# Row numbers for the marking of edges: from PSUM to SBUF, and the marking ahead of the queries' clamp

## The chip, the cores and the metric

The kernel runs on one core of one Trainium2 chip. The metric is the time of one execution on the device in microseconds. Five engines work side by side, each with its own list of instructions, and wait for one another by semaphores: TensorE (PE, with weight loads as PEld), VectorE (DVE), ScalarE (ACT), GpSimd (POOL) and SyncE (SP). On-chip data lies in SBUF, matmul results in PSUM.

## The reference

A graph layer on 6250 nodes with 256 features and 100,000 edges sorted by destination, a linear attention over the same nodes, and a slice attention behind both:

```python
xn = _layernorm(x, axis=-1)
# edges: att = softmax over each destination's edges of leaky_relu(a1[row] + a2[col])
v = jax.nn.leaky_relu(a1[row] + a2[col], negative_slope=LEAKY_SLOPE)
m = jax.ops.segment_max(v, row, num_segments=n)
ev = jnp.exp(v - m[row])
s = jax.ops.segment_sum(ev, row, num_segments=n)
att = ev / s[row]
out = jax.ops.segment_sum(att[:, None] * h[col], row, num_segments=n)
...
x = x + _L0_gnn_ref(xn, edge_index, ...) + _L0_mix_ref(xn[None], ...)[0]
x = x + _L0_ffn_ref(_layernorm(x, axis=-1)[None], ...)[0]
```

`_L0_mix_ref` is attention with the feature map elu + 1 in 8 heads. `_L0_ffn_ref` gives each node softmax weights over 64 slices in each of 8 heads, forms slice tokens, lets them attend to each other and spreads them back.

## The kernel before, in words

The nodes are cut into T = 50 tiles of R = 125 rows. The first stage (to about 420 us) normalises the tiles, computes the table of node features h with the two attention scalars (`node_table`, in HBM, TW = 258 numbers a row), and sorts the edges into groups that belong to one tile each; GpSimd scatters those groups to HBM (line 337) while VectorE makes one-hot arrays in 16 bit (lines 739, 741 and 745).

The second stage goes through work items. An item is Q = 17 columns of 128 edges of one tile; this input makes 50 of them. For each item:

- SyncE loads `item`: for each edge the number of its source node and the number of its row in the tile.
- GpSimd (`gather`, line 1037) fetches the table rows of the source nodes, one indirect DMA (line 1045) a column, 17 an item. The node numbers, which are the DMA's offsets, are read from `item` in SBUF. The parts are 8 and 9 columns, with a tiny addition (line 1043) ahead of each. The target `Gt` has U = 3 buffers, so GpSimd may run up to three items ahead.
- VectorE (`mark_rows`, line 1546) turns the row numbers of an item into a one-hot array `O`: the cast in line 1550 makes 16-bit numbers, and line 1553 compares each with `row_id`, the numbers 1 to 126. Both inputs are repeated by their access pattern. `row_id` is made in SBUF as `row_id_made` and, before the loop, copied into a spare part of PSUM bank 3 (line 1402), from where the comparison reads it.
- VectorE subtracts (`scores`, line 1565, part 0 and part 1, each behind the landing of its part of the gathers); ScalarE scales `O` with the scores (line 1264), VectorE takes the largest in each row (line 1572).
- TensorE turns `O`, spreads row values to edges, VectorE clamps the exponents (`exponents`, 1602 to 1611), ScalarE takes the exponential (1317), VectorE weighs `O` (`weigh`, line 1617), and TensorE sums the gathered rows with it (line 1116).
- Beside this run the linear attention of the tile (`query_below` 1456, `query_feature` 1464, `mix_in` 1478, `scale_q` 1470) and the slice weights (`soft_below`, `soft_divide` in line 1536, and others).

The order of the work is written out by hand: each engine has a function `step` that lists what it does for item i and, ahead, for item i + 1. On VectorE it is in line 1620. `maxima` (1574 to 1597) ends with line 1596.

The third stage computes the attention among slices and the output of all tiles, from about 1570 us to the end.

Of the kernel before, what the change touches and what calls it, by code (L numbers as in the profile page):

```python
# [5 lines left out]
F32 = mybir.dt.float32  # L6
I32 = mybir.dt.int32
BF16 = mybir.dt.bfloat16
# [9 lines left out]
RP = 126  # L18
# [60 lines left out]
def bass_gps(nc, x, src, dst, gnn_W, gnn_b, gnn_wa1, gnn_ba1, gnn_wa2, gnn_ba2,  # L79
# [3 lines left out]
    with ctx:  # L83
# [8 lines left out]
        bank = [psum[:, 512 * i:512 * (i + 1)] for i in range(8)]  # L92
# [15 lines left out]
        iota_r = keep.take(128, 128)  # L108
# [25 lines left out]
        with ExitStack() as _:  # L134
            a = Arena(rest, rest_at, REST_W)
# [767 lines left out]
        a = Arena(rest, rest_at, MIX_AT)  # L903
# [8 lines left out]
        with ExitStack() as _:  # L912
# [26 lines left out]
            local = a.take(128, Q, 2, dtype=BF16)  # L939
            row_id_made = a.take(128, RP, dtype=BF16)  # L940
            most = a.take(128, R)
# [18 lines left out]
            bT, bMost, bAgg, bSum, bF = (0, 1, 2), 3, 4, 5, 7  # L960
            bMix = bT[2]
            row_id_words = bank[bMost][:, 256:256 + RP // 2]
            row_id = row_id_words.bitcast(BF16)
            xn_in = a.take(128, U, DC, R)
# [25 lines left out]
            with nc.Block() as block:  # L990
# [359 lines left out]
                def _(dve):  # L1350
# [19 lines left out]
                    dve.memset(left, 0.0).then_inc(s_turned, NG)  # L1370
                    dve.tensor_copy(row_id_made, iota_r[:, 1:RP + 1]).then_inc(s_fin, 1)
                    dve.tensor_scalar(base, A12[:, :, 1], a2min[0:R], None, ALU.add).then_inc(s_base, 1)
# [28 lines left out]
                    dve.wait_ge(fw_psum, 2)  # L1401
                    dve.tensor_copy(row_id_words, row_id_made.bitcast(F32)).then_inc(s_base, 1)
                    dve.wait_ge(s_base, 6)

# [46 lines left out]
                    def query_below(m):  # L1451

                        dve.wait_ge(q_psum, U + m)
                        dve.wait_ge(q_made, DC * (m - 1))
                        for c in range(DC):
                            dve.tensor_scalar(q_exp[:, c, :], bank[bAgg][:, Q_AT + c * R:Q_AT + (c + 1) * R], bq[:, c:c + 1],
                                              0.0, ALU.add, ALU.min).then_inc(q_low, 1)
# [162 lines left out]
                    def step(i, u, k, ahead, tile=None):  # L1620
                        v, kv = (u + 1) % U, k + 1 if u == U - 1 else k
                        if tile is None:
                            tile = tile_of(i)
                        following = maxima(i)
                        query_below(i + 1)
                        mix_in(i, tile)
                        exponents(i, u)
                        if ahead:
                            mark_rows(i + 1, v, kv)
                            scores(i + 1, v, kv, 0)  # L1630
# [220 lines left out]
```

## Time and profile before

| | |
|---|---|
| median of 3 runs | 1709.47 us (1706.76 to 1715.13) |
| the profiled execution | 1706.76 us, its span 1704.7 us |
| PE, VectorE, ScalarE, GpSimd busy | 1391.3, 1346.2, 665.0, 1096.7 us |
| gathers (line 1045) | 850, 820.0 us busy, mean 965 ns |
| marking (line 1553) | 50, 1273 ns each |
| granted TensorE clock | 0.914 of full speed |

The span runs from the first to the last instruction of the profiled execution. A row of the timeline gives the start in us from the start of the span, the duration in us, engine, line and operation, what is written and read (`rest` and `big` are the two large SBUF arrays in which nearly all tiles lie, `psum` is PSUM), partitions x elements, and in brackets the idle time of the engine ahead of it and what ended it. "issue" there means that nothing in the profile was waited for. A row of a line gives minimum, median and maximum duration in ns.

### The profile page before, as it was taken

How to read it: one execution, taken by the hardware profiler on the slowest of the kernel's cores; microseconds unless marked ns; L12 is line 12 of the kernel's file. 1: busy time of each engine (PE TensorE's matmuls, PEld its weight loads, DVE VectorE, ACT ScalarE, POOL GpSimd, SP SyncE). 2: the span in 40 equal slices, each digit the busy share in tenths (PEclk: the TensorE clock that was granted, in tenths of full speed). 3: DMA queues.
4: the chain of work that ended last, by engine and by line, in shares of the span. 5: the costliest groups of instructions: out<-in, count | busy, mean ns of one | idle time of the engine just before them, and what ended most of it. 6: DMA issues, size and time to landing. Idle time of an engine off the chain costs nothing. (4 is left out here: it accounts for less than half of the span.)

```text
span 1704.7 us, 27654 instructions
## 1 busy us (share of the span) xinstructions
PE 1391.3 (82%) x8473; PEld 1102.2 (65%) x8473; DVE 1346.2 (79%) x4034; ACT 665.0 (39%) x1867; POOL 1096.7 (64%) x1196
## 2 busy tenths in 40 slices
PE   5449889885588888889888888888888888886799
PEld 3237777774466676767767666666666666664587
DVE  8798999996388888887888878888888887883244
ACT  0014344332155545454554545455545444441000
POOL 0027888886777777777777777777777777730000
PEclk9669999998599999998998999998999998998599
DMA  9801111111444444444444444444444444521722
GB/s 89 156 5 55 49 47 52 47 51 41 113 121 128 125 124 123 124 124 124 123 125 120 127 120 125 123 122 123 122 120 122 123 125 122 149 62 45 281 75 73
DMA packets 118355, 180.11 MB, mean 106 GB/s; under 512 B 41727, under 2 KB 90238, under 8 KB 118207
## 3 DMA queue, kind: packets, MB, share of 16 engines
q0 software_dynamic: 44384, 113.26, 26.0%
q1 hardware_dynamic: 62735, 45.22, 12.3%
q10 hardware_dynamic: 11088, 19.87, 3.2%
q8 instruction: 67, 1.10, 0.3%
q14 instruction: 81, 0.66, 0.1%
HBM read 142.98 MB, written 35.29 MB: 105 GB/s over the span
## 5 line engine op out<-in xcount | busy, mean ns | idle before, releaser
L1045 POOL DMA_INDIRECT big<-node_table,rest x850 | 820.0, 965 | 245.5 <-issue 232.1
L1116 PE MATMUL psum<-big 128*125 128x257 f32 x1700 | 432.9, 412 | 72.8 <-DVE big L1617 72.8
L1116 PEld LDWEIGHTS psum<-big 128*125 128x125 f32 x1700 | 339.9, 205 | 137.4 <-DVE big L1617 79.7
L1264 ACT ACTIVATE rest<-big,rest 128x125 f32<-128x125 bf16 x850 | 268.4, 490 | 159.3 <-DVE rest L1565 158.2
L337 POOL DMA_INDIRECT edge_groups<-rest x112 | 141.7, 1265 | 80.3 <-DVE rest L760 52.6
L1617 DVE TENSOR_SCALAR big<-big,rest 128x125 f32<-128x125 bf16 x850 | 172.3, 296 | 0.0
L1572 DVE TENSOR_REDUCE rest<-rest 128x125 f32<-128x2125 f32 x50 | 118.3, 2367 | 32.1 <-ACT rest L1264 32.1
L1255 ACT COPY big<-psum 125x1024 bf16<-125x1024 bf16 x150 | 103.8, 763 | 38.2 <-PE psum L1093 38.2
L1151 PE MATMUL psum<-big 125*128 125x256 f32 x416 | 101.1, 387 | 0.0
L1137 PE MATMUL psum<-rest,big 128*125 128x512 f32 x208 | 99.7, 601 | 0.0
L1761 PE MATMUL psum<-rest,big 128*125 128x256 f32 x400 | 88.7, 384 | 2.0 <-DVE rest L1814 2.0
L1169 PEld LDWEIGHTS psum<-rest 128*125 128x125 f32 x200 | 25.9, 188 | 93.2 <-DVE rest L1464 92.9
L1761 PEld LDWEIGHTS psum<-rest,big 128*125 128x125 f32 x400 | 75.9, 190 | 15.2 <-DVE rest L1814 2.8
L1151 PEld LDWEIGHTS psum<-big 125*128 125x128 f32 x416 | 76.6, 194 | 9.0
L1144 PE MATMUL psum<-rest,big 125*128 125x126 f32 x416 | 60.4, 290 | 25.9 <-DVE big L1536 25.9
L1144 PEld LDWEIGHTS psum<-rest,big 125*128 125x128 f32 x416 | 52.6, 198 | 39.9 <-DVE big L1536 38.0
L745 DVE TENSOR_TENSOR rest<-rest,big 128x1792 f16<-128x1792 f16 x56 | 76.5, 1406 | 0.0
L349 POOL TENSOR_TENSOR big<-big 125x256 f32<-125x256 f32 x50 | 47.5, 950 | 39.6 <-ACT big L589 35.0
L1169 PE MATMUL psum<-rest 128*125 128x8 f32 x200 | 30.0, 258 | 51.7 <-DVE rest L1464 51.7
L586 ACT ACTIVATE big<-psum 125x256 f32<-125x256 f32 x50 | 19.2, 384 | 130.9 <-PE psum L489 130.9
L432 PE MATMUL psum<-rest 128*128 128x128 f16 x784 | 56.1, 233 | 13.3 <-DVE rest L745 13.3
L415 PE MATMUL psum<-big,rest 128*128 128x350 f16 x112 | 38.3, 342 | 33.0 <-DVE rest L709 31.8
(391 smaller groups left out, 2723.6 us busy)
## 6 DMA issues: line engine op xcount, KB each, us to landing
big<-node_table,rest POOLq DMA_INDIRECT x850, 2.9
slice_weights<-rest ACTq DMA_DIRECT2D x52, 252.0 KB, 3.0
big<-slice_weights ACTq DMA_DIRECT2D x25, 252.0 KB, 7.6
big<-slice_weights SPq DMA_DIRECT2D x25, 252.0 KB, 7.7
node_table<-big SPq DMA_DIRECT2D x50, 126.0 KB
normalised_turned<-big SPq DMA_DIRECT2D x50, 125.0 KB, 2.3
rest<-normalised_turned SPq DMA_DIRECT2D x50, 125.0 KB, 2.4
out_dram<-rest SPq DMA_DIRECT2D x50, 125.0 KB
```

Source lines behind the costliest of these rows:

```text
L337: pool.indirect_dma_start(groups, bass.IndirectOffsetOnAxis(ap=slot_buf[:, u, c:c + 1], axis=0), edge_buf[:, u, c * GS:(c + 1) * GS, :].re ...
L745: dve.tensor_tensor(twos(moved[:, h, :, 64 * f:64 * (f + 1)]), twos(pos_hot), pairs(of[:, at, :], HW, 64), ALU.mult).then_inc(moved_made, 1)
L1045: pool.indirect_dma_start(Gt[:, u, q * TW:(q + 1) * TW], None, table, bass.IndirectOffsetOnAxis(ap=item[:, u, 2 * q:2 * q + 1], axis=0)).t ...
L1116: mm = pe.matmul(bank[bAgg][0:R, 0:D + 1], P[:, u, q, :], Gt[:, u, q * TW:q * TW + D + 1], start=q == 0, stop=q == Q - 1)
L1137: mm = pe.matmul(bank[bF][0:R, :], yT[:, c, :], WL[:, c, :], start=False, stop=c == DC - 1)
L1144: mm = pe.matmul(bank[bF][:, c * RP:(c + 1) * RP], L[:, c * 128:(c + 1) * 128], ident_one, start=True, stop=True)
L1151: mm = pe.matmul(bank[bSum + c // 2][:, (c % 2) * D:(c % 2 + 1) * D], L[:, c * 128:(c + 1) * 128], y[:, u, :], start=False, stop=False, sk ...
L1255: act.copy(own_T[:, g * 1024:g * 1024 + w], bank[bT[g]][0:R].bitcast(BF16)[:, 0:w]).then_inc(s_turned, 1)
L1264: act.activation(V[:, :, q], O[:, u, q, 0:R], ACT.Copy, scale=score[:, u, q:q + 1]).then_inc(s_v, 1)
L1572: dve.tensor_reduce(most, V, AX, ALU.max).then_inc(s_most, 1)
L1617: dve.tensor_scalar(P[:, u, q, :], O[:, u, q, 0:R], weight[:, q:q + 1], None, ALU.mult).then_inc(s_w, 1)
L1761: mm = pe.matmul(bank[t % 4][0:R, 0:D], SW[:, t, c, 0:R], M2[:, c, :], start=c == 0, stop=c == IC - 1)
```

## The change

`row_id` stays in SBUF: the copy into PSUM and its wait are gone, and the comparison reads it where it was made. In VectorE's `step`, `mark_rows` of the next item stands ahead of `query_below` and no longer behind `exponents`. The two calls of `mark_rows` have the same arguments; the one ahead of the loop stays where it was.

```diff
@@ -937,7 +937,7 @@
             item = a.take(128, U, Q * 2, dtype=I32)
             score = a.take(128, U, Q)
             local = a.take(128, Q, 2, dtype=BF16)
-            row_id_made = a.take(128, RP, dtype=BF16)
+            row_id = a.take(128, RP, dtype=BF16)
             most = a.take(128, R)
             Wsl, bx, bsl, temp = a.take(G, G), a.take(G, FH), a.take(128, G), a.take(128, FH)
             fw_in, fw_psum, fw_done = sem("fw_in"), sem("fw_psum"), sem("fw_done")
@@ -959,8 +959,6 @@
             assert NG == 3
             bT, bMost, bAgg, bSum, bF = (0, 1, 2), 3, 4, 5, 7
             bMix = bT[2]
-            row_id_words = bank[bMost][:, 256:256 + RP // 2]
-            row_id = row_id_words.bitcast(BF16)
             xn_in = a.take(128, U, DC, R)
             q_exp, q_in = a.take(128, DC, R), a.take(128, DC, R)
             qn = a.take(128, DC, R)
@@ -1368,7 +1366,7 @@
                     dve.memset(AGG, 0.0).then_inc(s_fin, 1)
                     dve.tensor_copy(ident16, ident).then_inc(s_set, 1)
                     dve.memset(left, 0.0).then_inc(s_turned, NG)
-                    dve.tensor_copy(row_id_made, iota_r[:, 1:RP + 1]).then_inc(s_fin, 1)
+                    dve.tensor_copy(row_id, iota_r[:, 1:RP + 1]).then_inc(s_fin, 1)
                     dve.tensor_scalar(base, A12[:, :, 1], a2min[0:R], None, ALU.add).then_inc(s_base, 1)
                     dve.wait_ge(s_base, 1)
                     dve.tensor_copy(base_parts[:, :, 0], base).then_inc(s_base, 1)
@@ -1399,8 +1397,6 @@
                         dve.tensor_copy(WxT[:, 2 * i:2 * i + 2, :].rearrange("p h d -> p (h d)"), bank[i][0:G, :]
                                         ).then_inc(fw_done, 1)
                     dve.wait_ge(fw_psum, 2)
-                    dve.tensor_copy(row_id_words, row_id_made.bitcast(F32)).then_inc(s_base, 1)
-                    dve.wait_ge(s_base, 6)
 
                     def heads(p):
                         return temp[0:p].unsqueeze(2).to_broadcast([p, FH, G])
@@ -1622,11 +1618,12 @@
                         if tile is None:
                             tile = tile_of(i)
                         following = maxima(i)
+                        if ahead:
+                            mark_rows(i + 1, v, kv)
                         query_below(i + 1)
                         mix_in(i, tile)
                         exponents(i, u)
                         if ahead:
-                            mark_rows(i + 1, v, kv)
                             scores(i + 1, v, kv, 0)
                         query_feature(i + 1)
                         add_sums(i, used[(u - 1) % U], k + 1 if u == 0 else k + 2)
```

VectorE in one step of the loop, before, from the end of `maxima` to the first half of `scores`:

```order
L1596 TENSOR_TENSOR rest<-rest 125x1
L1456 TENSOR_SCALAR rest<-psum,rest 128x125 x2
L1478 ISA
L1478 SCALAR_TENSOR_TENSOR X<-psum,rest,X 125x256
L1602 TENSOR_REDUCE rest<-psum 128x34
L1605 TENSOR_TENSOR rest<-rest 128x17
L1607 SCALAR_TENSOR_TENSOR rest<-rest 128x17
L1609 TENSOR_TENSOR rest<-rest 128x17
L1611 TENSOR_SCALAR rest<-rest 128x17
L1550 CAST rest<-rest 128x34
L1553 TENSOR_TENSOR big<-psum,rest 128x2142
L1565 TENSOR_SCALAR rest<-big,rest 128x8
```

The same place with the change; its line numbers are 4 lower from here on, so L1549 is the marking and L1546 its cast:

```order
L1592 TENSOR_TENSOR rest<-rest 125x1
L1546 CAST rest<-rest 128x34
L1549 TENSOR_TENSOR big<-rest 128x2142
L1452 TENSOR_SCALAR rest<-psum,rest 128x125 x2
L1474 ISA
L1474 SCALAR_TENSOR_TENSOR X<-psum,rest,X 125x256
L1598 TENSOR_REDUCE rest<-psum 128x34
L1601 TENSOR_TENSOR rest<-rest 128x17
L1603 SCALAR_TENSOR_TENSOR rest<-rest 128x17
L1605 TENSOR_TENSOR rest<-rest 128x17
L1607 TENSOR_SCALAR rest<-rest 128x17
L1561 TENSOR_SCALAR rest<-big,rest 128x8
```

The cast and the marking moved from behind the exponents to ahead of `query_below`, and the marking no longer lists psum among what it reads. Nothing else changes its place on VectorE in the loop; the other engines have the same lists as before.

## Rows read from the trace of the kernel before

**Rows 1.** The page: span, and part 1, busy us, share, instructions.

```profile
span 1704.7 us, 27654 instructions
...
PE 1391.3 (82%) x8473; PEld 1102.2 (65%) x8473; DVE 1346.2 (79%) x4034; ACT 665.0 (39%) x1867; POOL 1096.7 (64%) x1196
```

**Rows 2.** Line L1045, the gathers: durations, idle time before, who waited, landing.

```profile
L1045 POOL DMA_INDIRECT big<-node_table,rest x850: 942/946/1345, 423.8 to 1508.8; - x170
...
  issue: 232.1, 760
  POOL rest L1043: 0.9, 6
...
  DVE rest L1565: 31.3, 24
...
DMA to landing us min/median/max: 2.7/2.9/4.1
```

**Rows 3.** VectorE's waits: first row 1100 to 1434 us, then 470 to 780 us.

```profile
DVE rest L1565 <- DMA big<-node_table,rest: 19.8, 15, 2.6
...
DVE rest L1583 <- issue: 5.9, 14, 0.4
```

**Rows 4.** Timeline of GpSimd (start, us, line); the last row is VectorE's.

```profile
490.76 0.97 POOL L1045 DMA_INDIRECT big<-node_table,rest  x1
...
512.31 0.97 POOL L1045 DMA_INDIRECT big<-node_table,rest  x1
...
1118.33 0.97 POOL L1045 DMA_INDIRECT big<-node_table,rest  x1
...
1122.10 1.25 POOL L1045 DMA_INDIRECT big<-node_table,rest  x1 [0.30 <-issue]
...
1129.97 0.95 POOL L1045 DMA_INDIRECT big<-node_table,rest  x1 [0.30 <-issue]
...
1132.47 0.95 POOL L1045 DMA_INDIRECT big<-node_table,rest  x1 [0.30 <-issue]
...
1140.14 0.97 POOL L1045 DMA_INDIRECT big<-node_table,rest  x1
...
1508.82 0.94 POOL L1045 DMA_INDIRECT big<-node_table,rest  x1 [0.30 <-issue]
...
1512.28 0.23 DVE L1565 TENSOR_SCALAR rest<-big,rest 128x9 f32<-128x9 f32 x1
```

**Rows 5.** Timeline of VectorE, one late step.

```profile
1121.83 0.69 DVE L1536 TENSOR_TENSOR big<-big,rest 125x512 f32<-125x512 f32 x1
...
1129.45 0.16 DVE L1596 TENSOR_TENSOR rest<-rest 125x1 bf16<-125x1 f32 x1
1129.53 0.60 DVE L1456 TENSOR_SCALAR rest<-psum,rest 128x125 f32<-128x125 f32 x2
1130.61 0.48 DVE L1478 SCALAR_TENSOR_TENSOR X<-psum,rest,X 125x256 f32 x1 [0.47 <-PE psum L1193]
...
1132.13 0.18 DVE L1550 CAST rest<-rest 128x34 bf16<-128x34 int32 x1
1132.34 1.27 DVE L1553 TENSOR_TENSOR big<-psum,rest 128x2142 bf16<-128x2142 bf16 x1
```

**Rows 6.** Timeline in the stage before: VectorE, then GpSimd.

```profile
257.76 2.02 DVE L741 TENSOR_TENSOR rest<-rest 128x3584 f16<-128x3584 f16 x1
...
257.88 2.73 POOL L337 DMA_INDIRECT edge_groups<-rest  x1 [0.30 <-issue]
...
L337 POOL DMA_INDIRECT edge_groups<-rest x112: 954/983/2761, 91.8 to 416.5; - x112
```

**Rows 7.** Line L1553, the marking: ns min/median/max, first and last start.

```profile
L1553 DVE TENSOR_TENSOR big<-psum,rest x50: 1273/1273/1275, 449.4 to 1504.5; 128x2142 bf16<-128x2142 bf16 x50
```

**Rows 8.** Lines L739 and L741, the same columns.

```profile
L739 DVE TENSOR_TENSOR rest<-rest x28: 1093/1094/1787, 55.7 to 396.2; 128x1792 f16<-128x1792 f16 x28
...
L741 DVE TENSOR_TENSOR rest<-rest x28: 2018/2020/2551, 56.7 to 397.2; 128x3584 f16<-128x3584 f16 x28
```

## The prediction, made before the changed kernel ran

> **What bounds the kernel now.** I started with busy time by engine, to see whether one engine is full. None is: PE 82%, VectorE 79%, GpSimd 64% of the span of 1704.7 us [rows 1]. Those shares are means over stages, and the change touches only the stage of the 50 work items. Next I read what ended the idle time before the costliest line of that stage, GpSimd's gather. The 850 gathers start between 423.8 and 1508.8 us, and of the idle time before them 232.1 us is "issue" (760 times, about 0.3 us each) while only 0.9 us is a wait for anything else [rows 2]. So GpSimd never waits for a buffer: a gather is 0.946 us busy plus 0.30 us in which it prepares the next one, 17 of them an item, one behind the other for 1085.0 us. It is 64% busy and yet has no room at all in this stage.
>
> Does anybody need those gathers at once? In the waits of VectorE between 470 and 780 us the longest in total is 5.9 us, before L1583, and the gathers do not appear, but from 1100 to 1434 us the costliest wait is L1565 for the gathers, 19.8 us in 15 items [rows 3]. The compute chain starts far behind GpSimd (the first rows are marked at 449.4, 25.6 us after the first gather), is a little quicker than it, and catches up towards the middle of the stage (24 waits for gathers in all [rows 2]); from there nearly every item waits for its gathers. At the end the last gather starts at 1508.82; with its median landing of 2.9 us it is there at 1511.7, and the scores that need it start at 1512.28, 0.6 us later [rows 2, 4]. So the gather queue bounds the stage, from 424 us to its end, and the 190 us behind it (1512.28 to 1704.7) are untouched by the change.
>
> One item costs GpSimd 21.55 us before the compute has caught up (490.76 to 512.31) and 21.81 us after (1118.33 to 1140.14) [rows 4]. The difference leads to the point of this case. One gather in each of the later items takes 1.25 us in place of 0.95: the one that starts at 1122.10, while VectorE is in L1536 [rows 4, 5]. L1536 reads two operands, both in SBUF. It ends at 1122.52. The gather is 0.30 us too long, so it got what it needed at 1122.10 + 0.12, had that been free, and was held until 1122.52. The same in the stage before: L741, two SBUF operands, runs from 257.76 for 2.02 us; the GpSimd transfer that starts at 257.88 takes 2.73 us, where most of its line take 0.98. It is 1.75 us too long, and from 0.12 us after its start to the end of L741 it is 1.78 us [rows 6]. So a GpSimd indirect DMA reads something about 0.12 us after its start, and a two-SBUF VectorE instruction that is running then holds it until it ends.
>
> **L1553 and why it costs nothing now.** The marking of rows reads 128 x 2142 elements with one operand from PSUM, takes 1.273 us, and runs 50 times [rows 7]. With a gather start every 1.25 us one gather's read falls into nearly every one of the 50. At 1132.34 to 1133.61, for example, a gather starts at 1132.47; by the rule above it would have been held for 1.0 us, and it took 0.95 us [rows 4, 5]. A VectorE instruction with an operand in PSUM does not hold GpSimd.
>
> **Part 1: row_id goes to SBUF.** Now the marking has both operands in SBUF. Its own duration: L739 takes 1.094 us for 1792 elements of 16 bit and L741 2.020 us for 3584, 0.517 ns an element, so 2142 take 1.094 + 350 x 0.000517 = 1.27 us [rows 8]; unchanged. The removed copy of row_id into PSUM is one small instruction, about 0.2 us, in the preparation while the gathers already run: nothing.
>
> The tier table of the Trainium skill ("VectorE: DVE Perf Modes", section "The perf-mode tier table") gives tensor_tensor 1x with any PSUM operand and 2x for 16-bit data in SBUF. By that the old form would be the slow one and the move would save about 1.1 us of VectorE an item. The row of 1.273 us [rows 7] lies on the 2x line of the two SBUF rows, so there is nothing to save.
>
> What it adds is the holding of the gather. How much depends on where in the 1.27 us the read falls, so the place of the marking has to be worked out.
>
> **Part 2: the marking moves ahead of query_below.** On VectorE, in one step of the loop, the cast and the marking stood behind the clamp of the exponents (L1611) and stand now behind the last piece of maxima (L1596). Times of one late step [rows 5]: L1596 at 1129.45, L1456 at 1129.53. The cast takes the place of L1456: 1129.53. The marking follows 0.21 us behind, as now (1132.13 to 1132.34): it runs from 1129.74 to 1131.01, 2.6 us earlier. Behind it are query_below, mix_in (which now waits 0.47 us for PE [rows 5]) and the exponents. Delayed by 1.4 us, mix_in finds PE long done, so the 0.47 us goes and the marking's time is hidden to that extent; the exponents start 0.9 us later, the scores behind them 0.5 us earlier. Waiting for the exponents are ScalarE's Exp (L1317), needed only by the weighing 3 us further on, and query_exp, needed by query_feature, which is behind the exponents on VectorE. PE's next wait, for query_feature (L1464), ends 0.5 us earlier. None of it decides: a shorter compute chain only waits longer for the gathers in the bound stretch. What can it bring? At the end of the stage at most the 0.6 us by which compute lags the last landing. The loads of the items, which the marking also waits for, come more than an item ahead, since the gathers have used them.
>
> **The price.** In that late step a gather starts at 1129.97 [rows 4]; it reads at 1130.09 and is held until 1131.01: 0.92 us. This phase repeats, because in the bound stretch everything on VectorE is timed from the landing of the last gather of the item, and L1536, which comes ahead of the marking, keeps its own place against the gathers and its 0.30 us. So 0.90 us an item there (rounded down for the spread of landings). Before the compute has caught up the phase is not fixed by this, and the mean over a period is half the instruction: (1.27 x 1.27 / 2) / 1.25 = 0.64 us. GpSimd will need 21.8 + 0.9 = 22.7 us an item. The compute chain of a late item is 21.81 - 19.8 / 15 = 20.5 us without its wait, and 20.0 without the 0.47; earlier items are up to 1 us longer, or the compute would have caught up sooner than it did. So its 25.6 us behind GpSimd shrink to the 14.0 us of the bound state (1132.34 - 1118.33) in 11.6 / 2.7 = 4 to 11.6 / 1.2 = 10 items, where it took some 25 before. The bound stretch has 40 items.
>
> - Marking: 40 x 0.90 + 10 x 0.64 = 42.4 us.
> - Items that get the bound state's 21.81 in place of 21.55 because compute catches up earlier: 15 x 0.26 = 3.9 us.
> - Compute lag at the last landing: -0.6 us.
> - Sum +45.7 us, on the profiled execution's 1706.76 us (span 1704.7): 1752.5 us. The median of the runs is 1709.47, 2.7 above the profiled one, so 1752 is 2.5% above it.
>
> Bounds of the unknown. Held at random phase in all items: 50 x 0.64 + 3.9 - 0.6 = 35 us, 1742. If items near the end of such a spread have the read just ahead of the marking's end, 50 x 0.5 = 25 us, and the same 3.3: 1735. The highest is a gather that starts with the marking, 1.27 - 0.12 = 1.15 us each, 57 us, with the 3.3: 1767. No read is caught twice, and none is missed for long, since the marking is as long as the gather's period.
>
> **Rivals.**
> 1. The gathers are held at other phases than mine (steps stretched by PE or by a late landing shift them): 0.6 to 0.75 us on average, 50 x 0.6 + 3.9 - 0.6 = 33 to 41, so 1740 to 1747 us. For it: there are waits for gathers up to 2.6 us where the mean is 1.3 [rows 3]. Against: the late steps I compared repeat within 0.1 us.
> 2. Other side: this form, with both inputs broadcast views, does not hold GpSimd, and the gather cadence stays 1.25 us. Price of the marking 0; the 0.47 us an item of the reorder only deepens the wait for gathers; the end moves by -0.6 us: 1706, no change. It decides from the point where the marking's second operand costs GpSimd nothing. Against: L741 and L1536 have broadcast operands too, L741 in 16 bit, and both hold.
> The Trainium skill says both things on one page ("SBUF - State Buffer", section "Who interferes with whom"): a VectorE instruction with two SBUF inputs contends with a GpSimd instruction that reads SBUF; and in an old probe tensor_tensor did not stall a DMA issued by GpSimd. By the second reading rival 2 is right; the gather of 1.25 us and the transfer of 2.73 us [rows 4, 6] speak for the first: the offsets of the gathers (item) lie in SBUF.
> 3. Faster: GpSimd is not the bound after all and each item saves its 0.47 us, 50 x 0.47 = 23 us: 1683. Against: the waits of rows 2 and 3; it needs rival 2 as well.
> 4. Worse: marking falls to one element a cycle in its new place, about 2.3 us, and holds gathers 1.6 us on average: +80 us, 1787. Against: L739 and L741 with 0.517 ns an element [rows 8].
>
> **Chances.** Forecast (1747 to 1768) 0.62, rival 1 0.24, rival 2 0.08, rival 3 0.03, rival 4 0.03. The range leaves out rivals 2 to 4 and a bit of the edges: 1734 to 1768. About 0.5% is what a measurement can tell from no change: faster 0.03, same 0.08, slower 0.89.
>
> **What would show it.** The marking still 1.26 to 1.28 us, with two SBUF operands; the gather that starts 0.1 to 0.5 us after it 1.6 to 1.9 us instead of 0.95, once an item; the period of GpSimd's items about 22.7 us; the mean of the gathers 0.965 + 45/850 = 1.02 us; VectorE's wait at the second scores of an item from about the 8th item on, some 2.7 us each (1.3 + 0.9 + 0.47); mix_in without wait; and about 190 us behind the stage as before. I am wrong if the gathers keep their mean of 0.965 us, or if they are held and the period does not grow, which would mean that "issue" hides slack.

## The result, and the profile after

The changed kernel takes 1742.09 us, the median of 4 runs (1740.88 to 1742.86). The kernel before took 1710.6 us on the same chip (median of 4, 1706.76 to 1715.13). The ratio is 1.0182, with a 95% interval from 1.0165 to 1.02: slower by 31 us. The forecast was 1752 us, with a range from 1734 to 1768. The time lies in the range, but in the bracket of rival 1 (1740 to 1747), not in that of the forecast (1747 to 1768).

The profiled execution took 1743.75 us. The page of the changed kernel, with the answers to [rows 1], [rows 2] and [rows 7] (a group of part 5 reads: busy us, mean ns of one | idle us of the engine just before them, and what ended most of it):

```profile
span 1741.9 us, 27653 instructions
...
PE 1405.2 (81%) x8473; PEld 1112.0 (64%) x8473; DVE 1340.7 (77%) x4033; ACT 662.8 (38%) x1867; POOL 1133.4 (65%) x1196
...
L1043 POOL DMA_INDIRECT big<-node_table,rest x850 | 857.6, 1009 | 245.6 <-issue 231.5
...
L1549 DVE TENSOR_TENSOR big<-rest 128x2142 bf16<-128x2142 bf16 x50 | 63.8, 1275 | 1.7
```

VectorE has less to do than before (1340.7 us busy against 1346.2) and the kernel is slower. One engine is busy for longer: GpSimd, 1133.4 us against 1096.7. Its gathers (line 1043 now, 1045 before) are as many, the idle time ahead of them is the same, and the mean of one went from 965 to 1009 ns: 850 x 44 ns = 37.4 us. The span grew by 1741.9 - 1704.7 = 37.2 us. The marking itself (line 1549) is as long as it was.

The lines by themselves (columns as in [rows 2]; the second and third fence are other views of the same trace):

```profile
L1043 POOL DMA_INDIRECT big<-node_table,rest x850: 942/947/2036, 424.2 to 1545.9; - x170
...
  issue: 231.5, 756
...
  DVE rest L1561: 84.0, 39
```

```profile
L1549 DVE TENSOR_TENSOR big<-rest x50: 1274/1274/1297, 448.9 to 1539.8; 128x2142 bf16<-128x2142 bf16 x50
```

VectorE's waits between 1100 and 1434 us (engine, line, what it waited for: us in total, times, longest), beside the first row of [rows 3]:

```profile
DVE rest L1561 <- DMA big<-node_table,rest: 29.0, 14, 3.1
DVE rest L1466 <- PE psum L1181: 10.6, 14, 2.4
```

The stretch from the first to the last gather was 1085.0 us and is 1121.7 us. VectorE waits for gathers 39 times in place of 24, for 84.0 us in place of 31.3 (2.2 us on average in place of 1.3), and the longest wait of the whole stage is 3.3 us. The median gather is untouched; it is a few that are long, up to 2036 ns. Where the time goes is to be seen in two steps that follow each other (timeline of the changed kernel in order of time, some rows of VectorE, GpSimd and TensorE):

```profile
1244.33 1.27 DVE L1549 TENSOR_TENSOR big<-rest 128x2142 bf16<-128x2142 bf16 x1
1244.54 1.88 POOL L1043 DMA_INDIRECT big<-node_table,rest  x1 [0.30 <-issue]
...
1257.28 0.23 DVE L1561 TENSOR_SCALAR rest<-big,rest 128x9 f32<-128x9 f32 x1 [3.11 <-DMA big<-node_table,rest]
...
1259.97 1.88 PE L1142 MATMUL psum<-rest,big 125*128 125x126 f32 x8 [2.86 <-DVE big L1532]
...
1261.64 3.32 PE L1114 MATMUL psum<-big 128*125 128x257 f32 x10
...
1265.63 0.42 DVE L1466 TENSOR_TENSOR rest<-rest,psum 128x250 f32<-128x250 f32 x1 [1.35 <-PE psum L1181]
...
1268.61 0.95 POOL L1043 DMA_INDIRECT big<-node_table,rest  x1 [0.30 <-issue]
...
1268.79 1.27 DVE L1549 TENSOR_TENSOR big<-rest 128x2142 bf16<-128x2142 bf16 x1
...
1269.86 1.02 POOL L1043 DMA_INDIRECT big<-node_table,rest  x1 [0.30 <-issue]
...
1279.07 0.23 DVE L1561 TENSOR_SCALAR rest<-big,rest 128x9 f32<-128x9 f32 x1 [0.44 <-DMA big<-node_table,rest]
...
1281.76 1.16 PE L1142 MATMUL psum<-rest,big 125*128 125x126 f32 x8 [0.19 <-DVE big L1532]
...
1282.75 2.34 PE L1114 MATMUL psum<-big 128*125 128x257 f32 x10
...
1285.76 0.42 DVE L1466 TENSOR_TENSOR rest<-rest,psum 128x250 f32<-128x250 f32 x1 [0.24 <-PE psum L1181]
...
1289.14 1.87 POOL L1043 DMA_INDIRECT big<-node_table,rest  x1 [0.30 <-issue]
```

The first two rows are the prediction's mechanism. The gather starts at 1244.54; from 0.12 us later to the end of the marking (1245.60) it is 0.94 us, and the gather is 1.88 - 0.95 = 0.93 us too long. The step behind it is what the prediction did not have. The next item's last gather landed 3.11 us after VectorE was ready for it, TensorE stood idle 2.86 us with it, and its 8 matmuls then took 1.88 us where they take 1.16 a step later. The next marking starts 11.51 us after the second scores (1257.28 to 1268.79). By then one gather has read 0.06 us ahead of it (1268.61 + 0.12), and the next reads 0.08 us before its end and is 0.07 us too long. One step on, TensorE has hardly waited (0.19 us), the way from the second scores to the marking is 9.85 us (the next marking starts at 1288.92), and a gather is held for 0.92 us again.

The same stretches, from the second scores to the next marking, with the granted clock (columns: busy us of PE, PEld, VectorE, ScalarE, GpSimd with the number of instructions, then the granted clock, the DMA share, GB/s):

```profile
1257.30:1268.80 11.50, 8.82 (x42) 7.63 (x43) 8.25 (x29) 4.72 (x15) 8.89 (x11) 0.85 0.47 127
1279.00:1288.90 9.90, 9.71 (x55) 8.07 (x54) 8.24 (x28) 4.72 (x15) 7.85 (x9) 1.00 0.51 134
```

VectorE and ScalarE do the same work in both stretches (8.25 and 8.24, 4.72 and 4.72 us). The clock is 1.00 in the short one, the level of 2.4 GHz throughout, and 0.85 in the long one, where 3.4 us run at the level of 1.2 GHz: 11.50 x 0.15 / 0.5. The rows above show where the longer stretch loses its time. The 18 matmuls of lines 1142 and 1114 take 1.88 + 3.32 = 5.20 us in it and 1.16 + 2.34 = 3.50 us in the short one, 1.70 us less. Behind them VectorE's line 1466 waits 1.35 us for TensorE in place of 0.24, and from there to the marking both steps take 3.16 us. So in this pair of steps the slower TensorE work accounts for the 1.66 us between the two ways.

I took the hold of each of the 50 markings from the trace: the length above 0.946 us of the gather whose read falls under it. Six consecutive items (times in us):

```
marking at   hold    wait for the       clock from those scores   from those scores
                     last gather after  to the next marking       to the next marking
1199.74      0.94    3.07               0.85                      11.51
1224.16      0.09    0.47               1.00                       9.86
1244.33      0.93    3.11               0.85                      11.51
1268.79      0.07    0.44               1.00                       9.86
1288.92      0.93    3.09               0.85                      11.50
1313.36      0.07    0.49               1.00                       9.89
```

Not all items alternate. Over 40 items, the sixth to the 45th, the clock in that stretch is below 0.9 in 15 (mean way to the next marking 11.78 us, next hold 0.27 us) and not in 25 (9.89 us, 0.85 us). All 15 stand behind one of the 20 waits for gathers of over 2.8 us; behind the other 20 items, whose waits are below 2 us, the clock never fell. The lowered clock does not always shorten the hold: in two of the 15, where the way was only 11.26 and 11.27 us, the next gather started just behind the marking and was held 1.07 and 1.09 us. Over all 50 markings the mean hold is 0.61 us, 30.5 us in all.

### The profile page after: what moved, and what is told of

It reads as the page before. It is cut to its first block and busy times, and to the rows that moved or that the text cites. A ratio compares the mean times of both kernels' runs of the same rounds, so it can differ in the third digit from the quotient of the medians.

```text
span 1741.9 us, 27653 instructions
## 1 busy us (share of the span) xinstructions
PE 1405.2 (81%) x8473; PEld 1112.0 (64%) x8473; DVE 1340.7 (77%) x4033; ACT 662.8 (38%) x1867; POOL 1133.4 (65%) x1196
## 5 line engine op out<-in xcount | busy, mean ns | idle before, releaser
L1043 POOL DMA_INDIRECT big<-node_table,rest x850 | 857.6, 1009 | 245.6 <-issue 231.5
L1114 PE MATMUL psum<-big 128*125 128x257 f32 x1700 | 428.2, 409 | 79.4 <-DVE big L1613 79.4
L1142 PE MATMUL psum<-rest,big 125*128 125x126 f32 x416 | 74.1, 333 | 72.0 <-DVE big L1532 72.0
L1142 PEld LDWEIGHTS psum<-rest,big 125*128 125x128 f32 x416 | 63.5, 233 | 90.8 <-DVE big L1532 89.6
L1561 DVE TENSOR_SCALAR rest<-big,rest 128x8 f32<-128x8 f32 x100 | 23.0, 231 | 84.0 <-DMA big<-node_table,rest 84.0
L1549 DVE TENSOR_TENSOR big<-rest 128x2142 bf16<-128x2142 bf16 x50 | 63.8, 1275 | 1.7
```

Source lines behind the costliest of these rows:

```text
L1043: pool.indirect_dma_start(Gt[:, u, q * TW:(q + 1) * TW], None, table, bass.IndirectOffsetOnAxis(ap=item[:, u, 2 * q:2 * q + 1], axis=0)).t ...
L1114: mm = pe.matmul(bank[bAgg][0:R, 0:D + 1], P[:, u, q, :], Gt[:, u, q * TW:q * TW + D + 1], start=q == 0, stop=q == Q - 1)
L1142: mm = pe.matmul(bank[bF][:, c * RP:(c + 1) * RP], L[:, c * 128:(c + 1) * 128], ident_one, start=True, stop=True)
```

## The experiments

In the expectations, theory C is what the two windows suggest: the longer wait for gathers idles TensorE, its clock falls, the chain to the next marking grows, and the gather's read slides towards the marking's end. The first six kernels look for the cause of the cost and of its size, then two take holds away, and the last four take up what was open then. Each was timed beside runs of the kernel before on its own chip, so the ratios are to be compared, not the microseconds. The diffs are shortened, and they are against the changed kernel where nothing else is said.

**Part 1 alone**: `row_id` in SBUF, the marking at its old place.

```diff
                         following = maxima(i)
-                        if ahead:
-                            mark_rows(i + 1, v, kv)
                         query_below(i + 1)
                         mix_in(i, tile)
                         exponents(i, u)
                         if ahead:
+                            mark_rows(i + 1, v, kv)
                             scores(i + 1, v, kv, 0)
```

> Part 1 alone: row_id in SBUF, the marking at its old place behind the exponents. Theory A (a VectorE instruction with two SBUF inputs holds the gather whose read falls into it, from 0.12 us after the gather's start to the instruction's end): in the bound stretch a gather starts 0.13 us after the marking, so it is held about 1.0 us there; with steps scattered as in the changed kernel the mean is 0.6 to 1.0 us, the gathers' mean rises to 1.00 to 1.02 us and the time to 1740 to 1760. Theory B (the reorder costs, not the place of row_id): no hold, 1710. Whatever the phase, if the hold is a fixed mean of half the instruction, 1742.

Measured: 1729.53 us against 1703.46, ratio 1.015 (1.0116 to 1.0183). Its gathers, in the page of this kernel:

```profile
L1043 POOL DMA_INDIRECT big<-node_table,rest x850 | 849.8, 1000 | 245.6 <-issue 232.2
```

A late step of its timeline:

```profile
1192.31 1.28 DVE L1549 TENSOR_TENSOR big<-rest 128x2142 bf16<-128x2142 bf16 x1
...
1192.43 1.97 POOL L1043 DMA_INDIRECT big<-node_table,rest  x1 [0.30 <-issue]
```

The gather reads 0.24 us into the marking and is held 1.02 us. That is the number the rule gives for the old place from [rows 4, 5], where a gather started 0.13 us behind the marking. Here, too, it is not in every item: the mean hold is 0.52 us, below the expected 0.6 to 1.0, and the time is below the expected 1740 to 1760 us. Over the sixth to the 45th item the hold behind a lowered clock (11 items) is 0.13 us on average and 0.60 us behind the others. So most of the cost comes with the operand's place alone. What the move of the marking adds to it (1.0182 against 1.015) is within the two intervals; the gathers' mean, 9 ns lower than in the changed kernel, puts it at 850 x 9 ns = 8 us.

**The marking between `query_below` and `mix_in`**, `row_id` in SBUF.

```diff
                         following = maxima(i)
+                        query_below(i + 1)
                         if ahead:
                             mark_rows(i + 1, v, kv)
-                        query_below(i + 1)
                         mix_in(i, tile)
```

> The changed kernel with the marking 0.5 us later, between query_below and mix_in, both inputs in SBUF as in it. Theory A with a steady phase: the marking of a late step runs from 1130.26 to 1131.53 on the scale of rows 4 and 5; the gather that starts at 1129.97 has read by 1130.10, the next reads at 1131.35 and is held 0.18 us. So 9 us for 50 items and up to 4 for catching up earlier: 1715 to 1725. If what counts is only that 1.27 us of two-SBUF work runs beside the gathers (a mean of half the instruction wherever it stands): 0.6 us an item as in the changed kernel, 1742.

Measured: 1728.76 us against 1703.46, ratio 1.0135 (1.0104 to 1.0166). The page:

```profile
L1043 POOL DMA_INDIRECT big<-node_table,rest x850 | 849.0, 999 | 245.5 <-issue 231.5
```

Two of its late steps in the timeline:

```profile
1189.17 1.27 DVE L1549 TENSOR_TENSOR big<-rest 128x2142 bf16<-128x2142 bf16 x1
1190.12 1.15 POOL L1043 DMA_INDIRECT big<-node_table,rest  x1 [0.30 <-issue]
...
1212.85 1.28 DVE L1549 TENSOR_TENSOR big<-rest 128x2142 bf16<-128x2142 bf16 x1
1213.46 1.48 POOL L1043 DMA_INDIRECT big<-node_table,rest  x1 [0.30 <-issue]
```

In the undisturbed step the hold is 0.20 us as worked out (1190.44 - 1190.24). In the other it is 0.53 us, because the marking came later. Of the sixth to the 45th item, 20 of 40 have a lowered clock ahead of the next marking (mean way 12.05 us, hold 0.62) and 20 do not (10.41 us, hold 0.26). The expectation took the calm phase for all items, +5 to +15 us, and the kernel is 23 us slower (0.0135 x 1705). The same slide that makes the kernel after cheaper than forecast makes this one dearer.

**Needless matmuls against the idle of TensorE.** In the changed kernel, TensorE does 12 more matmuls in each step, ahead of the turning of the weights.

```diff
                         turn_inverse(i + 1)
+                        for _ in range(12):
+                            pe.matmul(bank[bMost][0:R, 256:512], ones3[:, 0:R], bias3[:, 0:256], start=True, stop=True)
                         turn_weights(i)
```

> The changed kernel with 12 needless 16-bit matmuls of 256 columns (about 1.3 us) on TensorE in each step, ahead of its wait for the slice weights, where it idles 2.9 us in the late steps. Theory C (my steady phase was broken by TensorE's granted clock falling to half after that idle time, which makes the chain to the next marking 1.5 us longer every other step): the idle time falls to about 1.6 us, the clock stays up, the read falls 0.35 us into nearly every marking, the mean hold rises from 0.61 to 0.85 to 0.93 us and the kernel gets slower: 1750 to 1756. Rival (something else scatters the steps, late landings for one): mean hold and time as in the changed kernel, 1742, or a few us more for the matmuls in the first items.

Measured: 1744.27 us against 1703.46, ratio 1.0219 (1.0184 to 1.0254). The page:

```profile
L1043 POOL DMA_INDIRECT big<-node_table,rest x850 | 856.1, 1007 | 245.6 <-issue 231.3
```

The clock now stays up in 35 of the 40 items (hold 0.74 us) and falls in 5 (hold 0.15). The mean over these 40 is 0.67 us against 0.63 in the kernel after, and over all 50 it is 0.60 against 0.61. Theory C expected 0.85 to 0.93, so its expectation missed: the clock stayed up, but the hold behind a full clock fell from 0.85 to 0.74 us, which the clock does not explain. The interval overlaps that of the kernel after, so the time decides nothing.

**The marking in two instructions**, at the place of the changed kernel.

```diff
-                        dve.tensor_tensor(O[:, u]..., local..., ALU.is_equal).then_inc(s_rows, 1)
+                        for lo, hi in ((0, 8), (8, Q)):
+                            mm = dve.tensor_tensor(O[:, u, lo:hi]..., local[:, lo:hi]..., ALU.is_equal)
+                        mm.then_inc(s_rows, 1)
```

> The changed kernel with the marking cut in two instructions, columns 0 to 7 and 8 to 16 of the item, both inputs in SBUF, at the same place. Theory A: a gather is held only to the end of the instruction it meets. The first half takes about 0.67 us, the read falls 0.35 us into it and is held 0.3 us, the second half meets none: 17 us for 50 items, with the catching up 1725 to 1733. If the gather waits for VectorE to have no two-SBUF instruction at all, or if only the sum of such time counts, it stays at 1742 or goes up by the 0.15 us of one more instruction.

Measured: 1721.53 us (5 runs) against 1703.46, ratio 1.0086 (1.0057 to 1.0115). That is some 15 us above the kernel before; 16 to 24 were expected (1725 to 1733 from 1709), so a little less than expected, and in the direction of theory A. The page:

```profile
L1043 POOL DMA_INDIRECT big<-node_table,rest x850 | 840.5, 989 | 245.6 <-issue 231.9
```

A late step of its timeline (the two instructions are one row, 1.34 us):

```profile
1227.46 1.34 DVE L1550 TENSOR_TENSOR big<-rest 128x1008 bf16<-128x1008 bf16 x2
1227.67 1.29 POOL L1043 DMA_INDIRECT big<-node_table,rest  x1 [0.30 <-issue]
```

The gather starts 0.21 us behind the marking, as in the kernel after, and is held 0.34 us, not 0.93. It gets its read when the first instruction (0.68 us) ends, although the second stands right behind it. So the hold is until the end of one instruction, and shorter instructions make it shorter.

**More filler, in both kernels**: 24 needless matmuls in the changed kernel and 20 in the one with the marking between, for items 10 to 44.

```diff
                         turn_inverse(i + 1)
+                        if isinstance(i, int) and i >= 10:
+                            for _ in range(24):
+                                pe.matmul(bank[bMost][0:R, 256:512], ones3[:, 0:R], bias3[:, 0:256], start=True, stop=True)
                         turn_weights(i)
```

> The changed kernel with 24 needless 16-bit matmuls of 256 columns (about 2.6 us) ahead of TensorE's wait for the slice weights, in items 10 to 44 only. Theory C (the granted clock falls after the 2.9 us of idle time there, which makes the chain to the next marking 1.5 us longer and moves the read out of the marking): hardly any idle time is left, the clock stays up, nearly every marking of these items holds a gather 0.93 us, the mean over all marks rises from 0.61 to 0.8 or more and the kernel is 5 to 10 us slower than the changed one, ratio to before 1.022 to 1.026. Rival (the scatter has another source): mean hold 0.6, ratio 1.018.

> The same with 20 such matmuls in the kernel that has the marking between query_below and mix_in, where in calm steps the read falls 1.08 us into the marking (held 0.19) and in those with the lowered clock 0.6 to 0.7 us (held 0.6). Theory C: now the needless work makes the kernel faster. All items from 10 to 44 are calm, the mean hold falls from 0.43 to 0.25 to 0.3 us, the ratio to before from 1.0135 to 1.008 to 1.011. Rival (matmuls on TensorE only add to the compute chain, or the clock has nothing to do with the phase): ratio 1.0135 or more.

Measured: 1785.47 us for the first, ratio 1.0479 (1.0463 to 1.0494), and 1739.66 us for the second, ratio 1.02 (1.018 to 1.022), both against 1705.2. VectorE's waits of the first, between 600 and 1434 us:

```profile
DVE rest L1542 <- ACT rest L1293: 97.1, 31, 3.4
```

The wait for gathers has nearly gone (11.1 us in 7 waits) and one for ScalarE, which copies what TensorE turned, stands in its place. A step takes 23.8 us there (items 10 to 44), against 22.4 in the changed kernel. The filler was too much: the compute became the bound. The mean hold is 0.62 us where theory C expected 0.8 or more, but with markings that are no longer timed by the gathers this says nothing for or against it. In the second the mean hold fell from 0.43 to 0.23 us (gathers' mean 999 to 984 ns), the direction of theory C, while its time rose because compute bounds it as well (VectorE's largest wait is there, too, for ScalarE, 63.7 us).

**The inverse of `soft_divide` in PSUM.** This is the kernel before, with one of the two SBUF operands of line 1536 moved into a free part of PSUM bank 3.

```diff
-            top, tot, inv = (a.take(R, FH) for _ in range(3))
+            top, tot = (a.take(R, FH) for _ in range(2))
...
+            inv = bank[bMost][0:R, 384:384 + FH]
```

> The kernel before with inv, the second operand of soft_divide (L1536), in PSUM bank 3. Theory A: L1536 no longer holds a gather (8.6 us in all in the kernel before), the gathers' mean falls from 965 to 955 ns, and since the gathers bound the second half of the stage the time falls by 3 to 8 us, ratio 0.995 to 0.998. Rival (holding is only seen, not paid, because compute is late by itself): gathers shorter, ratio 1.000.

Measured: 1700.87 us (12 runs) against 1705.2, ratio 0.9967 (0.9951 to 0.9982), as expected. The page of this kernel, and its line:

```profile
L1046 POOL DMA_INDIRECT big<-node_table,rest x850 | 812.1, 955 | 245.6 <-issue 233.3
```

```profile
L1537 DVE TENSOR_TENSOR big<-big,psum x52: 686/686/687, 481.0 to 1557.6; 125x512 f32<-125x512 f32 x52
```

The gathers' mean falls from 965 to 955 ns, 8.5 us, and no gather is held by this line any more. It is the change of this case read backwards: one operand from SBUF to PSUM, no fewer instructions, a faster kernel.

**The marking early, without a hold.** The marking stands behind `mix_in`, its second operand is in PSUM (the row numbers of the item, copied into free words of bank 2), and the inverse of `soft_divide` too; `row_id`, the first operand, is in SBUF. The diff is against the kernel before.

```diff
+            local_words = bank[bMix][:, 80:80 + Q]
+            local = local_words.bitcast(BF16).rearrange("p (q w) -> p q w", w=2)
...
+                        dve.tensor_copy(local_words, local_made.bitcast(F32)).then_inc(s_local, 1)
...
                         mix_in(i, tile)
-                        exponents(i, u)
                         if ahead:
                             mark_rows(i + 1, v, kv)
+                        exponents(i, u)
+                        if ahead:
                             scores(i + 1, v, kv, 0)
```

> No operand pair in SBUF in either long instruction: inv in PSUM bank 3, the marking behind mix_in with its second operand copied to PSUM bank 2 (one more instruction of 0.2 us). Theory A: neither holds a gather, only the weighing's 6 to 7 us are left; compute is quicker by up to 0.3 us an item, which the gathers absorb. Ratio 0.993 to 0.998. If the hold came from the marking's first operand or from its duration and not from a second SBUF operand, gathers are held 0.2 to 0.6 us an item again: 1.005 to 1.015.

Measured: 1697.82 us (10 runs) against 1705.2, ratio 0.9965 (0.9953 to 0.9976). The line of the marking in its trace:

```profile
L1554 DVE TENSOR_TENSOR big<-rest,psum x50: 1269/1270/1272, 450.7 to 1492.8; 128x2142 bf16<-128x2142 bf16 x50
```

No marking holds a gather (gathers' mean 957 ns). It is the fastest kernel of the case, though not to be told from the one before it.

**The same without the inverse**: the early marking with a PSUM operand alone. The diff is against the kernel just shown, the time is compared with the kernel before.

```diff
-            inv = bank[bMost][0:R, 384:384 + FH]
+            top, tot, inv = (a.take(R, FH) for _ in range(3))
```

> The marking behind mix_in with its second operand copied to PSUM, inv in SBUF as before: the reorder without the marking's hold. Theory A: the marking holds nothing, L1536 its 8 to 12 us, the time is that of the kernel before within 0.3%. If moving the marking costs anything by itself, it shows here: over 1.005.

Measured: 1705.22 us (10 runs) against 1705.2, ratio 1.0007 (0.9994 to 1.002), as expected. The page:

```profile
L1045 POOL DMA_INDIRECT big<-node_table,rest x850 | 821.3, 966 | 245.5 <-issue 231.5
```

No marking holds a gather here either, and line 1534, the `soft_divide` of this kernel, holds them 6.3 us in all (8 to 12 were expected). Moving the marking ahead of `exponents` costs and brings nothing where no gather is held. The place of the changed kernel itself, ahead of `query_below`, was not tried with a PSUM operand: at that moment TensorE writes the banks that have the free words, and this would need waits of its own.

**TensorE's sums ahead of the turning of the weights**, to give it work while VectorE waits for gathers without adding any: in the changed kernel, in the one with the marking between, and in the fastest.

```diff
                         turn_inverse(i + 1)
-                        turn_weights(i)
                         sum_edges(i, u, GROUPS[3:])
+                        turn_weights(i)
                         spread_inverse(i + 1)
```

> The changed kernel with one swap on TensorE: the last 5 of the 17 sums of an item stand ahead of the turning of the slice weights and no longer behind it, so that 2.3 us of needed work fill most of the 2.9 us in which TensorE idles in the late steps; nothing is added. Theory C (the clock falls behind that idle time, the chain to the next marking grows 1.5 us, and the read falls late in the marking): the falls move away or vanish, most late steps are calm, nearly every marking holds a gather 0.93 us, the mean rises from 0.61 to 0.8 or more, and the kernel is slower than the changed one although TensorE waits less: ratio 1.021 to 1.026. Rival (the scatter has another source, or the swap simply helps): mean 0.6, ratio 1.018 or less.

> The same swap in the kernel with the marking between query_below and mix_in, where calm steps hold 0.19 us and the others 0.6. Theory C: calm steps nearly throughout, the mean hold falls from 0.43 to 0.2 to 0.28 us, and here the swap makes the kernel faster, ratio from 1.0135 to 1.005 to 1.010. Rival: no change of the mean, ratio 1.0135.

> The swap in the kernel without holds (marking behind mix_in with an operand in PSUM, inv in PSUM). If the gathers bound it, the swap changes nothing: ratio 0.9965 again. If late items are lost to TensorE's chain at the end of the stage, it gains up to 3 us: 0.995.

Measured: ratios 1.0183 (1.0145 to 1.0221), 1.0235 (1.0204 to 1.0265) and 1.0683 (1.066 to 1.0707), the last 1820.48 us against 1705.2. VectorE's first wait between 600 and 1434 us in the first of them:

```profile
DVE rest L1539 <- ACT rest L1290: 77.5, 38, 3.0
```

The same stretch of the third, its GpSimd waits and then its windows:

```profile
POOL big L1046 <- issue: 162.1, 539, 0.3
POOL rest L1044 <- PE psum L1117: 81.4, 35, 2.6
```

```profile
600.00:1434.00 834.00, 705.05 (x3981) 558.39 (x3980) 621.77 (x2310) 378.01 (x1049) 581.74 (x665) 0.86 0.42 112
```

None of this is what theory C expected. In the first, VectorE never waits for a gather and the clock stays up from the sixth item on, but the mean hold is 0.47 us where 0.8 or more was expected; its ratio is that of the rival. What waits for the turned weights now comes behind the sums, and the compute chain bounds this kernel. In the second the gathers still bound the stage (VectorE waits 69.4 us for them between 600 and 1434 us), and the mean hold went from 0.43 to 0.48 us where 0.2 to 0.28 was expected. The third was expected to keep its ratio. Its compute chain bounds it by far: GpSimd waits 81.4 us for buffers that TensorE has not yet released, where the kernel before never waited for one in earnest [rows 2], and the clock of the whole stretch is 0.86. Why the swap costs this kernel so much more than the other two stays open. Since the swap changes the chain by itself, these kernels do not tell theory C from its opposite.

## Why the prediction was right, and where it was not

Right, with their numbers:

- **GpSimd's gathers bound the stage.** Over all kernels in which VectorE still waits for gathers, the time follows their mean: (mean - 965 ns) x 850 gives +37, +30, +29, +36, +20, +1, -8.5 and -7 us for after, part 1 alone, between, 12 matmuls, split, late PSUM and the two with the inverse in PSUM; the ratios x 1705 us give +31, +26, +23, +37, +15, +1, -6 and -6. The exception is the second kernel with the sums first, +30 against +40: there 203.7 us lie behind the start of the last gather, in the kernel between 195.0. The profiled execution of the kernel before was the shortest of its 4 runs (1706.76), and that of after (1743.75) lies above its 4 runs, so the difference of profiles (37 us) is larger than that of the medians (31). Over all 35 runs of the changed kernel that are on record the median is 1741.7 us, and beside the later kernels the kernel before took 1703.5 and 1705.2 us, so 31 us may be a little low.
- **A two-SBUF instruction of VectorE holds the gather whose read falls into it, until its end**, read at 0.12 us: 0.93 us predicted as 0.92 at the new place; 1.02 at the old; 0.20 between; 0.34 when split. With one operand in PSUM, 0 in 50.
- **The marking keeps its length** (1274 ns against 1273), which leaves nothing of rival 4. The Trainium skill's table of modes ("VectorE: DVE Perf Modes", "The perf-mode tier table") has tensor_tensor at 1x with an operand in PSUM. By the rows of both kernels the two forms are equally fast, so the measurement decides against it here.
- **The 0.47 us of `mix_in` go** (its wait for PE is 2.9 us in 2 times) **and bring nothing**, and the stage behind is untouched: 1741.9 - 1549.6 = 192.3 us behind the last scores, 192.4 before.
- VectorE catches up in 5 items (first wait for a gather in the sixth, 0.5 us, then 3.1); 4 to 10 were predicted.

The Trainium skill has the rule in "SBUF — State Buffer", section "Who interferes with whom": a VectorE instruction with two SBUF inputs contends with a GpSimd instruction that reads SBUF. By that, the trace agrees (30.5 us of holds, none with a PSUM operand). Its remark there that tensor_tensor did not stall GpSimd's DMAs in an old probe, which would have made rival 2 right, does not hold for these indirect DMAs.

Wrong, term by term. The excess of all gathers over 0.946 us is 53.5 us after and 15.9 before, so 37.6 us were added where the sum had 42.4 + 3.9 = 46.3:

- **Marking: 40 x 0.90 + 10 x 0.64 = 42.4 us; measured 30.5.** This is the term that was mis-sized. The first ten are near (mean 0.58), the other forty are not: 0.62 in place of 0.90. The 0.93 us is right in the calm step, but only some 20 of the 50 have it. The step that failed is "This phase repeats, because in the bound stretch everything on VectorE is timed from the landing of the last gather", with "None of it decides: a shorter compute chain only waits longer for the gathers". The longer wait stands in front of TensorE as well, and in 15 of 40 items the chain behind it is about 1.9 us longer at a lowered clock, which in most of them puts the read near the marking's end or just ahead of it. The phase that I had read in a few late steps of the kernel before was that of a kernel whose waits were 1.3 us on average and 2.6 at most. The change made them 2.2 on average and, in 20 of the 40 items, over 2.8. This is what rival 1 said ("steps stretched by PE or by a late landing shift them"), at 0.6 us a marking; I gave it 0.24 because the steps compared repeated.
- **Catching up earlier: 3.9 us; measured 3.0** for line 1532 (11.6 us of holds against 8.6), and 1.8 for the weighing (7.4 against 5.6) and 1.3 for line 1482, which I had at nothing.
- **Lag at the last landing: -0.6 us; measured +0.2.** The last scores start 1549.58 - 1545.92 = 3.66 us after the last gather, 3.46 before. The marking of the last item came late, so compute was not there in time.

Shown, not argued: that the hold exists, what it depends on, and that the slide in phase goes with the lowered clock in the means of four kernels (after, part 1 alone, between, 12 matmuls). For the pair of steps above the rows also show the way from the one to the other, TensorE's matmuls at the lower level. Partly open: how much of the missing 12 us the clock accounts for, since no kernel kept it up and left everything else as it was. The attempts either left a change of the hold that the clock does not explain (12 matmuls) or changed the compute chain. Nor is it settled why some waits of 3.1 us are followed by a lowered clock (as the one that ends at 1257.28) and some are not: the waits of 3.1 us that follow the markings at 570.90 and 593.71 were followed by 9.9 us at clock 1.00.

## What to carry to other kernels

Where GpSimd's queue of indirect DMAs bounds a stage, look at each VectorE instruction that takes both inputs from SBUF: it holds the transfer whose read falls under it until it ends, once an instruction, and the cures that worked here are one operand in PSUM (no hold) or a shorter instruction (0.34 us in place of 0.93). The busy time of VectorE shows nothing of it (it fell here); the mean and the maximum of GpSimd's transfers do. When such a cost depends on phase, a phase read from a few steps of the kernel before is no more than one of the cases: the change moves waits, and here the granted clock and the phase moved in the same items, so take the mean over the period as likeliest and the read phase as the edge.

## What was not expected of the hardware

**Who comes first matters both ways.** Twice in the kernel after, a gather starts 10 to 20 ns ahead of the marking (timeline, GpSimd and VectorE):

```profile
886.86 0.95 POOL L1043 DMA_INDIRECT big<-node_table,rest  x1 [0.30 <-issue]
886.87 1.30 DVE L1549 TENSOR_TENSOR big<-rest 128x2142 bf16<-128x2142 bf16 x1
```

Its read, 0.12 us in, falls within the marking, yet the gather is not held, and the marking is the longer by 23 ns (1297 in place of 1274); at 685.43 the same with 12 ns. So in this order VectorE loses 12 to 23 ns and GpSimd nothing, while the reverse costs GpSimd up to 1.1 us. The Trainium skill says, in the section named above, that issue order decides who blocks; these two pairs agree. The starts in the rows are not the whole of it, though: in three pairs of other kernels (two of them with the 12 matmuls, the markings at 1467.62 and 1490.70 us) the gather starts 18 to 23 ns behind the marking and is still not held, and the marking takes 1.32 to 1.33 us. From 47 ns behind on every gather was held, so the turn lies between 23 and 47 ns here.

**A PSUM operand costs VectorE nothing in these forms**: 686 ns in place of 692 for 125 x 512 32-bit elements (line 1537 of the kernel with the inverse in PSUM), 1270 ns in place of 1273 for the marking with the other operand there.

**Work for an idle TensorE is not free**, even where it has idle time: 20 to 24 matmuls a step turned a stage bound by GpSimd into one bound by compute, and the same work in another order took the fastest kernel from a ratio of 0.9965 to 1.0683.
